# Normalising an attention row block two blocks later in a fused transformer layer

**Profile.** One profiled execution on the slowest core, in us unless ns is written; L12 is line 12 of the kernel. 1 busy time (PEld: TensorE's weight loads), 2 busy tenths in 40 slices (PEclk: granted clock), 3 DMA queues, 4 the chain that ended last, 5 costly groups with the idle time before them and its releaser, 6 DMA issues.

```text
span 3888.5 us, 41348 instructions; the slowest of 8 cores (3838.5 to 3888.5 us)
## 1 busy us (share of the span) xinstructions
PE 2864.3 (74%) x14609; PEld 1248.7 (32%) x14609; DVE 1179.6 (30%) x2008; ACT 1719.0 (44%) x1969; POOL 338.9 (9%) x447
## 2 busy tenths in 40 slices
PE   5777668767668767678767676387678788788886
PEld 3422123212113212123212111132445555455554
DVE  3344354254344254354354343133000000000000
ACT  0035734735724836724736777145133333333333
POOL 1001110011110011110011110112200000000000
PEclk8679988979978989979979989688889999899898
DMA  5200000000000000000000000965810110101100
GB/s 77 33 6 9 17 19 9 6 25 9 9 25 12 6 25 9 25 12 9 6 25 9 20 14 9 197 214 199 153 49 28 33 50 29 54 28 33 50 28 22
DMA packets 71686, 154.58 MB, mean 40 GB/s; under 512 B 9760, under 2 KB 34496, under 8 KB 69440
## 3 DMA queue, kind: packets, MB, share of 16 engines
q0 software_dynamic: 34784, 100.96, 10.5%
q1 hardware_dynamic: 36704, 50.98, 4.5%
HBM read 134.88 MB, written 50.59 MB: 48 GB/s over the span
## 4 chain that ended last, share of the span: by engine, by line
PE 57%; ACT 14%; DVE 12%; issue 9%; DMA 8%; POOL 0%; DVEq 0%; ACTq 0%; SPq 0%; POOLq 0%
ACT arena L732 12%; PE ps L1176 11%; PE ps L1218 11%; PE ps L760 10%; PE ps L375 7%; PE ps L705 6%; PE ps L541 3%; DVE rowf L654 3%; PE ps L897 3%; DMA arena<-x 3%; DVE arena L741 2%; DMA arena<-w 2%; DVE rowf L653 2%; PE ps L416 2%; DMA arena<-wqkv 1%
## 5 line engine op out<-in xcount | busy, mean ns | idle before, releaser
L732 ACT ACTIVATE arena<-ps,cbt 128x1024 bf16<-128x1024 f32 x1152 | 1244.1, 1112 | 966.1 <-PE ps L705 963.7
L760 PE MATMUL ps<-arena 128*65 128x512 bf16 x2304 | 752.0, 410 | 375.8 <-DVE arena L741 203.6
L1176 PE MATMUL ps<-arena 128*128 128x256 bf16 x4096 | 552.2, 280 | 187.1 <-ACT arena L1204 168.2
L1218 PE MATMUL ps<-arena 128*128 128x512 bf16 x2048 | 538.0, 386 | 15.3 <-DMA arena<-w 15.3
L1176 PEld LDWEIGHTS ps<-arena 128*128 128x128 bf16 x4096 | 409.0, 100 | 358.3 <-issue 201.7
L1204 ACT ACTIVATE arena<-ps,b1f 128x256 bf16<-128x256 f32 x512 | 238.0, 475 | 610.3 <-PE ps L1218 608.3
L705 PE MATMUL ps<-arena 64*128 64x512 bf16 x2304 | 474.5, 410 | 0.0
L741 DVE TENSOR_TENSOR arena<-arena,masks_s 128x512 bf16<-128x512 bf16 x512 | 205.1, 443 | 655.0 <-ACT arena L732 654.4
L760 PEld LDWEIGHTS ps<-arena 128*65 128x65 bf16 x2304 | 169.4, 113 | 683.8 <-issue 673.4
L1248 DVE SCALAR_TENSOR_TENSOR arena<-ps,arena 128x512 f32<-128x512 f32 x64 | 40.4, 687 | 1047.7 <-PE ps L1228 1047.7
L375 PE MATMUL ps<-arena 128*128 128x512 bf16 x1024 | 299.3, 445 | 23.1 <-DVE arena L610 11.8
(11 more groups left out here) (92 smaller groups left out, 1450.4 us busy)
## 6 DMA issues: line engine op xcount, KB each, us to landing
rb<-r_s POOLq DMA_DIRECT2D x64, 256.0 KB, 3.3
arena<-x SPq DMA_DIRECT2D x8, 2048.0 KB, 10.3
x_s<-arena POOLq DMA_DIRECT2D x8, 2048.0 KB, 8.6
arena<-x_s SPq DMA_DIRECT2D x16, 1024.0 KB, 6.2
out<-arena POOLq DMA_DIRECT2D x16, 1024.0 KB, 8.3
arena<-x POOLq DMA_DIRECT2D x16, 512.0 KB, 7.3
attn_s<-arena POOLq DMA_DIRECT2D x8, 1024.0 KB, 5.2
arena<-attn_s SPq DMA_DIRECT2D x64, 128.0 KB, 10.6
```

The lines of the kernel that those rows point to most:

```text
L732: return sc.activation(Pb, quad, AF.Exp, bias=cbcol, scale=0.125)
L760: r = t.matmul(PS[0:65, 3072 + 512 * hh : 3584 + 512 * hh], va[:, 65 * (NKT * hh + j) : 65 * (NKT * hh + j) + 65], Pb[:, 512 * hh : 512 * ...
L1176: r = t.matmul(bank(bki)[:, 0:TGC], w1sb[:, FF * fc + 128 * hc : FF * fc + 128 * hc + 128], x2Tt[:, TGC * fc : TGC * fc + TGC], start=(fc ...
L1218: r = t.matmul(bank(2 + 2 * tc + oh), htile[:, 128 * tc : 128 * tc + 128], w2sb[:, 1024 * hc + 512 * oh : 1024 * hc + 512 * oh + 512], sta ...
```

**Starting point.**

| | before |
|---|---|
| time, median of 2 runs | 3869.22 us |
| profiled execution, its own time | 3890.03 us |
| span of the profiled core | 3888.5 us |
| TensorE matmul busy | 2864.3 us (74%) |
| ScalarE busy | 1719.0 us (44%) |
| VectorE busy | 1179.6 us (30%) |
| L653, 64 reciprocals | 213.8 us, 3341 ns each |
| L654, 64 reciprocals | 210.0 us, 3282 ns each |
| share of the chain that ended last, L653 and L654 | 2% and 3% |

**Reference program.**

```python
x = L0_attn_hidden_states                      # (8, 4096, 1024), float32
qkv = x @ c_attn_kernel.T + c_attn_bias
q, k, v = jnp.split(qkv, 3, axis=2)            # 16 heads of 64
scores = jnp.einsum('bqhd,bkhd->bhqk', q * scale, k) + causal_bias
attn = jnp.einsum('bhqk,bkhd->bqhd', softmax(scores), v).reshape(b, s, d)
x = layernorm(x + attn @ c_proj_kernel.T + c_proj_bias)
h = gelu(x @ w1 + b1)                          # 1024 -> 4096
x = layernorm(x + h @ w2 + b2)
```

**Patch.** The tail of group g is listed at the start of group g+2, not 6 units after the end of group g. In a pair with 8 groups the tails were listed at units 9, 17, 29, 45, 65, 89 and 117 and after the last unit. Now they are listed at units 12, 24, 40, 60, 84 and 112, and those of groups 6 and 7 both after the last unit.

```diff
         st_next = mk_st(0)
         for ui, (g, j) in enumerate(units):
-            while tail_due and ui >= tail_due[0]:
+            while pending_tail and g >= pending_tail[0][0] + 2:
                 flush_tail()
-                tail_due.pop(0)
...
             pending_tail.append((g, attnU, uev))
-            tail_due.append(ui + 6)
             uev_prev = uev
         while pending_tail:
             flush_tail()
```

**Forecast.** Attention was taken as bound by cross-engine chains, TensorE waiting for exponentials, masks and evictions, VectorE working in listed order. Adding 74 us at pair ends and returning 26 us inside pairs gave +48 us, about 3915 us; range 3875 to 3940 us.

**Effect.** Slower: a run takes 1.2% more time than it did.

The changed kernel is 1.21% slower: ratio to the kernel before 1.0121, 95% interval 1.0102 to 1.0141, which is +47 us of 3872.28 us (+39 to +55). The medians of all runs are 3952.72 us and 3872.28 us. Its span went from 3848.9 to 3895.7 us, +46.8 us.

The account below looks back on a forecast made before the run.

Parts of the forecast that it names:

- The large term: End of each pair: two tails together delay next masks and weight loads by 9.3 us; 8 x 9.3 = 74 us added.
- the small term: Inside pairs: four fewer exposed tails at 6.6 us of VectorE each, 4 x 6.6 = 26 us returned.
- The turn: End of a pair: second tail waits 2.7 us for the first's store, then takes 6.6 us; 74 us over eight.
- the wait for the store: At each pair's end, the second tail's reciprocals must wait for the first tail's store: 2.7 us of the 9.3.
- Exposed tails inside a pair: Tails cost 6.6 us where masks or next-pair preparation follow, nothing later; the moves return 26 us.
- Pairs 1, 3 and 5: Preparation runs to unit 78: five exposed tails before, four after, so -6.6 us each.
- Pairs 0, 2, 4 and 6: Up to unit 43: three exposed tails before (9, 17, 29), three after (12, 24, 40), so 0.
- Pair 7: Prepares nothing and loses its only exposed tail, at unit 9: -6.6 us.
- The rival of the prediction: Group starts: tails hide in existing waits; 21 give back some 4 us each, 84 us, time 3833 us; no separate chance.

**Why the prediction was right, and where its parts were not.**

The main cause of the 1.21% is the second tail at each turn of a head pair: the tails of the pair's last two groups now run one after the other while TensorE waits for the next pair's first mask. Put there alone, in the kernel before, it cost 79 us (ratio 1.0203). The other moved tails alone gave back 25 us (ratio 0.9935). Both together measured +47 us (ratio 1.0121, 1.0102 to 1.0141); the prediction was +48 us. The large term was right in its mechanism; that the sum came within 1 us is luck, since the errors of the small term cancelled.

**The turn.** The prediction said that two tails standing together delay the next pair's first mask and its weight loads by the 6.6 us of the second tail's reciprocals and 2.7 us of waiting for the first one's store, 9.3 us, and that this costs 8 x 9.3 = 74 us. That held, a little smaller. (Its two times, 788.9 and 786.1, are 2.8 us apart, not 2.7.) In the changed kernel VectorE waited 2.25 us for the store: it starts again 0.5 us before GpSimd issues the load, the instruction that the 2.7 us had been read from. The first masked product starts 17.55 us after the pair's last copy against 8.9 us before, +8.7 us. Seven turns cost 60.5 us on core 0 and the one before the barrier 8.4, 69 us in all. The run with the turn alone gave +79 us (69 to 88); 74 lies within it, and what fills the gap from 69 to 79 is open.

**What in the turn costs.** The prediction counted the wait for the store as a term by itself. With a second row for the reciprocals, so that the second tail's no longer wait for the first one's store, the changed kernel took 1.0114 times the kernel before, not told apart from 1.0121. The 2.2 us were lost again: the masks then ran beside GpSimd's multiplications and took 3.58 us in place of 1.43, and GpSimd, which does store, load and multiplications of one tail after the other, issued the next weights 26.6 us after the pair's last copy in either case. So the price of a turn is that of two whole tails in a row, on VectorE and GpSimd alike, and the wait for the store can't be taken off it alone. Which of the two engines holds the turn back more is not shown; two rows with the multiplications on another engine were not tried.

**Exposed tails inside a pair.** The prediction counted a tail as 6.6 us if masks or preparation of the next pair stand beside it and as 0 otherwise, found four fewer, and took off 26 us. The sum held: -25 us measured. Its parts did not; that their errors cancelled was luck. After minus before on core 0, the time of a pair's groups 1 to 5, from the last copy of group 0 to that of group 5, changed like this:

- Pairs 1, 3 and 5, predicted -6.6 us each, gave -1.8, +2.7 and +1.3. The count had five exposed tails before and four after, at one price. In the kernel before, those at units 9, 17 and 29 did hold TensorE up, by 6 to 7.1 us each. Behind those at 45 and 65, where the projection of V stands, TensorE waited only 0.9 to 2.1 us and 3.1 us, 13.3 us for all six against the 40 us that the prediction gave them. There was little to win by moving them. After the change the tail at 60 made it wait 4.15 us. Besides, a tail costs more than its time on VectorE: the one at unit 40 also stands ahead of the loads of V weights in GpSimd's queue, and the waits for those weights rose from 13.4 to 32.9 us in the three pairs (with the starts of groups alone changed).
- Pairs 0, 2, 4 and 6, predicted 0, gave -3.3, +0.9, -6.8 and -8.9. The count was right, three tails before and three after. But the tail taken from unit 9 gave back 5.9 to 9.2 us, the one that came to unit 40 cost 5.7 to 9.1, and those moved from 17 and 29 to 12 and 24 became cheaper, by up to 5.0 us (one became 0.3 us dearer).
- Pair 7, predicted -6.6, gave -9.1.

The tail at unit 45 of pair 1 in the kernel before, core 0, timeline. TensorE works beside its reciprocals and then waits 0.93 us:

```profile
595.19 3.34 DVE L653 RECIPROCAL rowf<-arena 1x512 f32<-1x512 f32 x1
...
598.46 3.28 DVE L654 RECIPROCAL rowf<-arena 1x512 f32<-1x512 f32 x1
...
602.43 1.03 PE L541 MATMUL ps<-arena 128*128 128x256 bf16 x8 [0.93 <-DVE arena L569]
```

The tail at unit 40 of pair 1 in the changed kernel, core 0. The load of V weights is issued behind the tail's multiplications, and TensorE waits for it:

```profile
588.43 1.26 POOL L685 TENSOR_TENSOR arena<-arena,rb 64x512 bf16<-64x512 f32 x1
589.64 0.60 POOL L238 DMA_DIRECT2D arena<-wqkv  x1
...
593.75 1.01 PE L519 MATMUL ps<-idb_s,arena 128*128 128x128 bf16 x8 [6.84 <-DMA arena<-wqkv]
```

**The clock, which the prediction left out.** TensorE's granted clock has two levels, 2.4 GHz (1.00) and 1.2 GHz (0.50), and the waits of 7 to 8 us behind a tail that are read here ended at the lower one. In the kernel before, core 0, it was 1.00 until 809 us, the engine stood idle from 807 until 814, and from 811 to 816 the clock was 0.50. What comes next runs at that clock. Behind the tail at unit 9 that was a projection. The timeline of the kernel before, core 0:

```profile
785.18 1.03 PE L760 MATMUL ps<-arena 128*65 128x512 bf16 x2 [7.01 <-DVE arena L741]
...
787.09 3.19 PE L375 MATMUL ps<-arena 128*128 128x512 bf16 x7 [0.34 <-issue]
```

The same projection in the changed kernel, core 0, with no tail ahead of it:

```profile
796.97 1.67 PE L375 MATMUL ps<-arena 128*128 128x512 bf16 x7 [0.16 <-issue]
```

The same seven matmuls took 1.67 us in place of 3.19. With the starts of groups alone changed, the projections were busy 219.6 us in place of 251.7 us on core 3, -32.1 us for the same 896 matmuls. The new places stand ahead of a pair of norms, one matmul each, so less work should fall into the slow stretch; that this is the reason for the gain is argued, not shown, since no run held the clock fixed. The gain, with TensorE's waits for masks down 53.4 us, for norms up 42.7 and for V weights up 19.5 (core 0), makes -23.3 us. It is a rough balance: on core 3 alone the four terms make -19.6 us.

**The rival of the prediction** was that a tail at the start of a group hides in the wait that TensorE has there anyway, with a time of 3833 us. It did not: at unit 12 the norm waited 8.26 us, where a first norm with no tail ahead of it waited 1.55 us at the start of a group, so all of the 6.6 us is paid. And with the tail of group 2 moved away from the start of its group, from unit 40 to 45, where neither norms nor loads of V weights stand behind it, and the tail of group 6 back at unit 117, the ratio to the kernel before fell from 0.9935 to 0.9764.

**What to carry to other kernels.**

When slow side work is listed later, follow it to the place where it piles up: here one tail more at each turn of a pair, a place with nothing to overlap it, cost 79 us, more than all other moves gave. With no second tail at the turns, and the tail of group 2 listed where no norm and no load of weights stands behind it, the same idea was 91 us faster than the kernel before. A delayed piece of side work is priced by what stands behind it on every queue that it uses (here VectorE's masks and norms, and GpSimd's weight loads), and by what the matmul engine does right after the stall. A sum that comes out right is not yet proof of its parts; a ledger by stage, taken at one recurring instruction of both traces, shows which ones cancelled.

**What the runs showed of the hardware.**

In the changed kernel with a second row for the reciprocals, core 0, four masks on VectorE (two bf16 operands from SBUF) took 3.58 us while GpSimd multiplied beside them from 770.37 to 773.02 us, and 1.43 us at the same turn in the kernel before with GpSimd issuing only DMAs. The Trainium skill, in "SBUF — State Buffer", section "SBUF: two separate sides", states that a VectorE operation with two SBUF inputs and a GpSimd operation that reads SBUF exclude each other for a whole instruction; by that rule the 2.15 us lost should be no more than the 2.6 us of the multiplications, and the trace agrees.

TensorE came back from waits for a tail at half its clock (0.50, the 1.2 GHz level). After the 8.26 us wait for a norm in the changed kernel, core 0, the granted clock was 0.50 from 811 to 815 us, 0.70 on average from 815 to 818 and 1.00 after that. After the 7.01 us wait for a mask in the kernel before it was 0.50 from 785 to 790 us, and after the 7.10 us wait for a norm 0.50 from 814 to 816 us.
